# A graph network with routed experts: the result ring moves to the weights' staging tile, and two adjacency loads move from the combine stage to the end of the expert stage

## What was changed

The tile `stage` is made twice as large, from 4·H to 8·H floats a partition; the four result buffers now lie in it, and the weights' staging uses its first half as before. `at_in_sb` holds adjacency blocks alone. SyncE issues the next layer's first two adjacency loads in stage B, after the last row load of that layer, and not in stage C between the first four fetches and the rest. The wait for every sent result stays in stage C, now behind all fetches and ahead of the next layer's weight loads.

```diff
-            stage_f = sb2("stage", [P, 4 * H], F32)
-            stage = stage_f[:].rearrange("p (u f) -> p u f", u=2)
-            y_sb = at_in_sb[:].rearrange("p u s d -> p (u s d)")[:, 0:4 * YRING * H].bitcast(F32).rearrange(
-                "p (u s f) -> p u s f", u=YRING, s=2)
+            stage_f = sb2("stage", [P, 2 * YRING * H], F32)
+            stage = stage_f[:, 0:4 * H].rearrange("p (u f) -> p u f", u=2)
+            y_sb = stage_f[:].rearrange("p (u s f) -> p u s f", u=YRING, s=2)
@@ phase_b of SyncE
                     with sp.Fori(1, loads) as i:
                         for p in range(2):
                             rows(i, p, row_of(2 * i + p))
+                    if not last:
+                        load_first(l + 1)
                     for p in range(2):
                         hold(sp, x_in[p], 16 * (loads_before + loads) + 1)
@@ phase_c of SyncE
                 def phase_c(l):
-                    for v in range(GOT):
-                        fetch_block(sp, y_got, l, v, v, P)
+                    fetch_results(sp, y_got, l)
                     every_quad_sent()
-                    load_first(l + 1)
-                    with sp.Fori(1, (NB - 1) // GOT) as i:
-                        for v in range(GOT):
-                            fetch_block(sp, y_got, l, GOT * i + v, v, P)
-                    fetch_block(sp, y_got, l, NB - 1, 0, LROWS)
```

## The computation

```python
h = relu(layernorm(x)) @ W_in + b_in
for l in range(3):
    agg = segment_sum(h[src], dst) / deg
    logits = concat([h, agg]) @ router_W[l] + router_b[l]
    vals, idx = top_k(logits, 2)
    gate_dense = zeros.at[rows, idx].set(softmax(vals))
    weak = relu(agg @ weak_W[l, e] + weak_b[l, e])                # 4 experts
    sh = relu(agg @ strong_W1[l, e] + strong_b1[l, e])
    strong = sh @ strong_W2[l, e] + strong_b2[l, e]               # 4 experts
    h = h + sigmoid(h @ conf_W[l] + conf_b[l]) * sum_e(gate * expert)
out = x + h @ W_out + b_out
```

## Where the time went without the edit

| | us |
|---|---|
| median of three runs | 1625.0 |
| lowest, highest | 1617.39, 1631.31 |
| the profiled execution | 1617.62 |
| its span in the profile | 1616.0 |
| TensorE busy in the span | 1273.5 (79%) |
| VectorE busy | 961.2 (59%) |
| ScalarE busy | 942.8 (58%) |
| GpSimd busy | 581.6 (36%) |
| DMA issued from at_scratch to at_in_sb | 75 of 800.0 KB, median 5.0 to landing |
| mean granted TensorE clock | 0.888 of full speed |

### Profiler output for the unedited kernel

How to read it: one execution, slowest core, us unless ns; L and a number is a source line. 1 busy time by engine, 2 the same in 40 slices (tenths; PEclk the granted TensorE clock), 3 DMA queues, 4 the chain that set the end, 5 groups by cost and what they waited for, 6 DMA issues and landing times. The chain is left out here.

```text
span 1616.0 us, 43438 instructions
## 1 busy us (share of the span) xinstructions
PE 1273.5 (79%) x7809; PEld 993.3 (61%) x7809; DVE 961.2 (59%) x3966; ACT 942.8 (58%) x2137; POOL 581.6 (36%) x685
## 2 busy tenths in 40 slices
PE   2889899984999858984599994696579997679636
PEld 2644444443777647983477773596467775579524
DVE  8799899970666545553356665553436666455334
ACT  1577777772666447772466653675346664577501
POOL 7365556101222244334212333533312223442322
PEclk9899999996999989995599997998569999899855
DMA  2036776765566343226456643532745552442265
GB/s 70 7 104 167 190 194 161 199 187 186 178 200 200 109 120 103 85 65 138 93 183 203 205 149 96 163 85 73 151 126 184 203 206 102 131 125 77 59 135 108
DMA packets 142379, 222.96 MB, mean 138 GB/s; under 512 B 32391, under 2 KB 110239, under 8 KB 142280
## 3 DMA queue, kind: packets, MB, share of 16 engines
q1 hardware_dynamic: 110872, 167.02, 35.3%
q0 software_dynamic: 31408, 54.84, 12.1%
HBM read 130.48 MB, written 96.12 MB: 140 GB/s over the span
## 5 line engine op out<-in xcount | busy, mean ns | idle before, releaser
L1759 PE MATMUL bank<-h_parts,shared 128*128 128x512 f32 x1875 | 484.7, 407 | 29.3 <-ACT shared L1370 29.3
L1759 PEld LDWEIGHTS bank<-h_parts,shared 128*128 128x128 f32 x1875 | 341.3, 191 | 92.5 <-issue 29.5
L1343 POOL DMA_INDIRECT token_results<-at_in_sb,dest x192 | 187.6, 977 | 285.4 <-ACT at_in_sb L1448 251.5
L1316 POOL DMA_INDIRECT slot_inputs<-phase_buffer,slot_now x150 | 147.2, 981 | 382.0 <-DVEq L1592 259.6
L1370 ACT ACTIVATE shared<-at_in_sb 128x640 fp32r<-128x640 f16 x375 | 242.6, 725 | 5.4 <-POOLq L947 3.1
L606 DVE TENSOR_SCALAR oh_m<-iota_m,key_m 128x400 f16<-128x400 f16 x980 | 234.8, 317 | 1.6 <-issue 1.2
L704 PE MATMUL bank<-oh_m,oh_s 128*128 128x400 f16 x980 | 197.1, 332 | 22.8 <-DVE oh_m L606 10.1
L140 PE MATMUL bank<-identf,h_new 128*128 128x128 f32 x200 | 62.2, 411 | 121.7 <-DVE h_new L990 112.3
L704 PEld LDWEIGHTS bank<-oh_m,oh_s 128*128 128x128 f16 x980 | 84.6, 96 | 114.4 <-issue 67.1
L492 ACT ACTIVATE oh_s<-bank 128x512 f16<-128x512 f32 x250 | 144.0, 599 | 0.8 <-PE bank L718 0.3
L479 ACT ACTIVATE piece<-bank 128x400 f16<-128x400 f32 x196 | 99.2, 506 | 64.8 <-PE bank L704 48.5
(11 more groups left out here) (198 smaller groups left out, 2467.6 us busy)
## 6 DMA issues: line engine op xcount, KB each, us to landing
at_in_sb<-at_scratch SPq DMA_DIRECT2D x75, 800.0 KB, 5.0
slot_inputs<-fill SPq DMA_DIRECT2D x24, 1161.0 KB, 9.1
phase_buffer<-slot_inputs SPq DMA_DIRECT2D x96, 258.0 KB, 2.9
at_scratch<-piece SPq DMA_DIRECT2D x25, 800.0 KB, 3.9
stage<-in_pieces SPq DMA_DIRECT2D x60, 256.0 KB
phase_buffer<-token_results SPq DMA_DIRECT2D x48, 128.0 KB, 2.4
phase_buffer<-token_results POOLq DMA_DIRECT2D x48, 128.0 KB, 3.6
token_results<-at_in_sb,dest POOLq DMA_INDIRECT x192
```

What stands on the lines that cost most here:

```text
L1316: nc.gpsimd.indirect_dma_start(out=slot_x[:], out_offset=bass.IndirectOffsetOnAxis(ap=slot_now[:, v % 2, k:k + 1], axis=0), in_=agg_out[:, ...
L1343: nc.gpsimd.indirect_dma_start(out=results[:], out_offset=bass.IndirectOffsetOnAxis(ap=dest[:, q, s:s + 1], axis=0), in_=y_sb[:, q, s], in ...
L1759: last = nc.tensor.matmul(bank[u][:, 0:2 * H], at_r[:, slot, s, :], h_parts[:, s].rearrange("p k f -> p (k f)"), start=(a + s == 0), stop= ...
```

## Expected

VectorE was taken to wait for GpSimd's first accumulating transfers, which share bandwidth with the adjacency loads. Losses of 1.4 and 1.16 us, together 2.6 us a boundary, gave some 5 us over two: 1625 - 5 = 1620 us, range 1609 to 1631.

## Timing with the edit

About level: a run takes 0.34% less time than it did.

| | before | after |
|---|---|---|
| median us, 20 runs each | 1623.93 | 1617.14 |
| lowest, highest | 1616.45, 1631.31 | 1608.75, 1624.99 |
| span of the profiled execution | 1616.0 | 1612.3 |

The ratio is 0.9966, with a 95% interval of 0.9953 to 0.998. Of 1623.93 us that is 5.5 us, between 3.2 and 7.6. (The two medians differ by 6.8 us, which the interval holds too.)

The account below looks back on a forecast made before the run.

Parts of the forecast that it names:

- The first sum: Start of stage C: without the loads, 0.9 us issue plus 3.6 us landing, 4.5 us against 5.9; 1.4 us lost before.
- The second sum: VectorE's second sum in stage C waits another 1.16 us for a transfer, counted as lost at each boundary.
- The cost at the end of stage B: Loads after the last row load, done near 727 us, meet only the last units' scatters; a little lateness is mostly hidden.
- the strongest way to a slower kernel: Loads slow the last scatters; GpSimd's additions start 4 us later at each boundary: 1628 us; slower by over 1% 0.06.
- The rest of stage C: Later sums run at the four-buffer ring's pace, about 8.4 us for four blocks; an earlier start carries through.

## Review

### Why the prediction was right, and where its terms were off

The outcome and its direction were as forecast: 1620 us was given as a gain of 5 us, and 5.5 us (3.2 to 7.6) were measured, with a median of 1617.14 us. The range given, 1609 to 1631 us, would have held a kernel without any gain as well (1623.93 us before), so the mechanism has to be judged by its terms. The main cause is the place of the two adjacency loads, 1.6 MB, which no longer run beside GpSimd's first accumulating transfers of each stage C. The profile shows it: from the start of the first addition to VectorE's first sum it took 5.88 and 5.74 us before, and 3.25 and 3.22 us after. With the result buffers moved and the loads left in place, the kernel took 1.0001 of the time of before (0.9984 to 1.0018) and showed 5.96 and 5.83 us; with the loads moved alone, to the end of stage C, it showed 3.40 and 3.31 us and took 0.998 (0.9963 to 0.9998). No time is shown for the new place of the buffers by itself. It is what lets the loads start while results are still being written.

Term by term, the sum of the prediction was less good than its total.

- **The first sum** was to come 1.4 us earlier; it came 2.6 and 2.5 us earlier. The time without loads beside it was taken as 0.9 us for one issue plus the median landing of 3.6 us over all 48 such transfers, 4.5 us together, and this was the term that was mis-sized: with the loads away the first sum took 3.25 us. The time to landing counts from the start of the issue, so the 0.9 us were counted twice: before the change the first addition started at 734.71 us, landed 5.7 us later, and VectorE's sum that waited for it began at 740.59. The rest of the difference is the median: without loads beside it the first transfer landed after 3.1 us, while the median over all stayed at 3.5 us.
- **The second sum** was to save its whole wait of 1.16 us; it saved 0.8 (3.05 to 2.25 us), since 0.35 us of issue remain.
- **The cost at the end of stage B**, where the loads now run beside GpSimd's last scatters, was said to be mostly hidden. The loads were done near 726 us, where 727 was forecast. Their cost was hidden in the first layer (first addition 12.81 us behind the last result, before 12.70), not in the second: 13.58 against 12.38, because GpSimd stood still for 1.5 us between the last scatters. With the loads at the start of stage B that wait is gone (12.35), and with the buffers moved but the loads left in stage C it is absent too (12.38), so it is the loads' cost. The prediction had named this mechanism as the strongest way to a slower kernel, at 4 us on each boundary; it came at 1.2 us on one.
- **The rest of stage C** was said to carry an earlier start through, at the pace of its four buffers. It did, within 0.6 us: from the second sum to GpSimd's last addition it took 46.18 and 46.12 us before, 46.73 and 45.72 after. VectorE's last four sums took longer (8.9 to 9.9 us before, 10.0 to 10.7 after), but the next stage does not hang on them: at the second boundary it starts 8.5 us behind GpSimd's last addition, before and after.

Added up over both boundaries: 5.1 us at the first sums and 1.6 at the second, less 1.3 before the first additions, 5.4 us. At the start of the next stages 5.3 us of it arrived: from the last expert result to VectorE's first instruction of the next stage it took 79.41 and 75.77 us before, 76.67 and 73.25 after. Both lie in the measured interval. That the total of 5 came so close is in part luck: 2.3 us too little at the first sums stood against 0.7 too much at the second and 1.3 left out before the first additions.

The trace also says why the gain is no larger. The loads' bytes did not go away, and most places for them cost something. Between the first four fetches and the rest they hold up the first two sums by 3.4 us. At the end of stage C they lengthen the run from the fifth to the 25th sum by 1.8 and 2.9 us; there the kernel took 0.998 of the time of before (0.9963 to 0.9998). At the end of stage B they hold up the last scatters by up to 1.2 us. At the start of stage B they spare the scatters, but the next stage starts no sooner than with the loads at the end of it (77.08 and 73.21 us behind the last expert result, against 76.67 and 73.25), and a wait of ScalarE for its rows cost 1.0 us in the second layer. The time was 0.999 of before (0.9974 to 1.0005); in the profiled execution TensorE's clock also fell to half for some 3 us of that layer's experts, which cost 1.5 us and which no run ties to the loads.

The Trainium skill, page "DMA: Bandwidth & Descriptors", section "Queues, rings and completion order", says that each DMA engine takes turns between the queues that have work for it, a packet at a time, and that within a queue a ring is consumed in order. The runs agree: with twice the bytes in SyncE's queue the first sum, which hangs on GpSimd's queue, came at most 0.13 us later (5.92 and 5.96 us, against 5.96 and 5.83 with the bytes single), while the fifth sum, which hangs on a fetch behind those bytes in SyncE's queue, came 3.7 and 3.6 us later behind the start of the first addition (18.45 and 18.52 us, against 14.76 and 14.88).

### What to carry to other kernels

A prefetch that nothing waits for can still sit on the critical path, through the transfers that run beside it; look for small transfers that an idle engine waits for, and put the prefetch where the DMA share is low (here, without the loads, 0.18 at the end of an expert stage and 0.46 at the start of the combining). Before two durations are added, look at where each starts: here the time to landing already held the issue, and 0.9 us went in twice. Follow a stage to the engine that lets the next one start, here GpSimd's last addition and not VectorE's last sum. And part a change before crediting it: here the moved tile alone gave 1.0001 of the time of before, and only kernels with moved loads brought the first sum forward.

### What the runs showed of the hardware

Two loads of 800 KB, sent in one queue 0.6 us behind the start of another queue's four accumulating transfers of 128 KB, slowed the first of these by 2.6 us (3.25 to 5.88 us from issue to sum; 3.1 to 5.7 us to landing). Two more such loads behind them hardly slowed it further (5.92 and 5.96 us, against 5.96 and 5.83). Their cost fell on what came later: the fourth addition's sum came 1.5 us later at both boundaries, and the sum that hung on a fetch behind them in the same queue 3.7 and 3.6 us later.
